# DLRM cross tower, one core: another order of the start-up transfers, picks and low weights

## The diff under test

SyncE issues tile 1's transfers in another order: the right operand of group 3 and left 0 first, the mix pieces, then groups 0 and 1 among the other lefts. The places at which ScalarE takes them, and the places of the transposes of tiles 1 and 2, move with them. TensorE's pick of group 2 for tile 0 goes ahead of the first contraction, followed by one matmul of no use to the result. The low weights are made on VectorE ahead of the first product instead of at the start of step 1, and the dense copy and the first high weights move to the front of ScalarE's program.

```diff
--- before.py
+++ after.py
@@ -96,11 +96,11 @@
 
 
 
-START_RIGHT = {(1, 3): (1, 6), (1, 0): (1, 8), (1, 2): (1, 9), (1, 1): (1, 10), (2, 0): (1, 13), (2, 1): (1, 14)}
-START_ROWS = {1: (0, 3), 2: (1, 5)}
+START_RIGHT = {(1, 3): (1, 8), (1, 2): (1, 9), (1, 0): (1, 10), (1, 1): (1, 4), (2, 0): (1, 13), (2, 1): (1, 14)}
+START_ROWS = {1: (0, 2), 2: (1, 10)}
 START_RELU0 = {0: (0, NP0), 1: (1, 14)}
 
-PICKED = {2: (0, 1), NGX: (1, 5), NGX + 1: (1, 5), NGX + 2: (1, 1), NGX + 3: (1, 1)}
+PICKED = {NGX: (1, 5), NGX + 1: (1, 5), NGX + 2: (1, 1), NGX + 3: (1, 1)}
 WARM = 3
 
 
@@ -345,19 +345,18 @@
             put_left(sp, 0, NA - 1)
             sp.wait_ge(x_saved, 16 * QUARTERS * 2)
             double_x(sp, 1)
-            put_right_x(sp, 1, 0)
-            for a in (0, 1):
-                put_left(sp, 1, a)
-            put_right_x(sp, 1, 1)
-            for a in (2, 3, 4):
-                put_left(sp, 1, a)
+            put_right_x(sp, 1, 3)
+            put_left(sp, 1, 0)
             for b in range(NBX):
                 put_left_mix(sp, 1, b)
-            put_right_x(sp, 1, 3)
             sp.wait_ge(x_doubled, 16)
             for b in range(NBX):
                 put_right_mix(sp, 1, b)
-            put_left(sp, 1, NA - 1)
+            put_right_x(sp, 1, 0)
+            put_left(sp, 1, 1)
+            put_right_x(sp, 1, 1)
+            for a in range(2, NA):
+                put_left(sp, 1, a)
 
             for s in range(TILES):
                 if s:
@@ -532,14 +531,16 @@
                 nc.tensor.matmul(acc1[:], ident[:], h_in[:, 0, :], start=True, stop=True)
             pe.wait_ge(picks_in, 32)
             pe.wait_ge(x_first_in, 16)
-            for g in (0, 1, 3):
+            for g in (0, 1, 3, 2):
                 pick_x(g)
+
+            nc.tensor.matmul(acc1[:], ident[:], h_in[:, 0, :], start=True, stop=True)
             pe.wait_ge(w_sum, 1)
             for n in range((TILES + 1) * NP + LOW_LAG):
                 s, j = at(n)
                 for g in range(NG):
                     if PICKED.get(g) == (s, j):
-                        (pick_x if g < NGX else pick_y)(g)
+                        pick_y(g)
                 if present(s, j):
                     if (s, j) == at(NP):
                         pe.wait_ge(w_his, 2)
@@ -584,9 +585,6 @@
             nc.vector.memset(right_sb[3 * P // 4:, RIGHT.index(("x", "mix")), :], 0.0).then_inc(padded, 1)
             nc.vector.memset(h_in[:, 0, :], 0.0).then_inc(zeroed, 1)
             nc.vector.memset(top1[:, 0, :], 0.0).then_inc(top_zeroed, 1)
-            dve.wait_ge(zeroed, 1)
-            dve.wait_ge(dense_t, 1)
-            nc.vector.tensor_copy(h_in[0:DENSE, 0, :], acc0[0:DENSE, :]).then_inc(dense_c, 1)
 
             def transpose(t):
                 dve.wait_ge(gathered[t], 16 * GATHERS)
@@ -600,12 +598,11 @@
             dve.wait_ge(w0_in, 16)
             nc.vector.tensor_tensor(w_full[:, 0:N0], w0_s[:, 0], w0_s[:, 1], ALU.add).then_inc(w_sum, 1)
 
-            def low_weights():
-                dve.wait_ge(w_his, 2)
-                nc.vector.tensor_tensor(w_lo[:, N0S:], w1_s, w_hi[:, N0S:].bitcast(F32), ALU.subtract) \
-                    .then_inc(w_los, 1)
-                nc.vector.tensor_tensor(w_lo[:, 0:N0S], w_full[:, N0 - N0S:N0], w_hi[:, 0:N0S].bitcast(F32),
-                                        ALU.subtract).then_inc(w_los, 1)
+            dve.wait_ge(w_his, 1)
+            nc.vector.tensor_tensor(w_lo[:, 0:N0S], w_full[:, N0 - N0S:N0], w_hi[:, 0:N0S].bitcast(F32),
+                                    ALU.subtract).then_inc(w_los, 1)
+            dve.wait_ge(w_his, 2)
+            nc.vector.tensor_tensor(w_lo[:, N0S:], w1_s, w_hi[:, N0S:].bitcast(F32), ALU.subtract).then_inc(w_los, 1)
 
             def sum_over_k(src, pair, dst):
                 return nc.vector.tensor_reduce(dst[:, 2 * pair * PART:2 * (pair + 1) * PART],
@@ -662,14 +659,12 @@
             dve.wait_ge(padded, 2)
 
             dve.wait_ge(w_sum, 1)
+            dve.wait_ge(w_los, 2)
             for n in range((TILES + 1) * NP + DVE_LATE):
                 s, j = at(n)
                 for t in (s + 1, s + 2):
                     if 1 <= t < TILES and rows_place(t) == (s, j):
                         transpose(t)
-                if n == NP:
-                    low_weights()
-                    dve.wait_ge(w_los, 2)
                 if present(s, j):
                     multiply(s, j)
                 if present(*at(n - DVE_LATE)) and kind(*at(n - DVE_LATE)) == "D":
@@ -735,11 +730,14 @@
                 nc.scalar.activation(by_sample(z[:, t % 2, :]), by_k(acc1[:]), ACT.Relu, bias=bias1[:]) \
                     .then_inc(z_ready, 1)
 
+            act.wait_ge(zeroed, 1)
+            act.wait_ge(dense_t, 1)
+            nc.scalar.copy(h_in[0:DENSE, 0, :], acc0[0:DENSE, :]).then_inc(dense_c, 1)
+            act.wait_ge(w_sum, 1)
+            nc.scalar.copy(w_hi[:, 0:N0S], w_full[:, N0 - N0S:N0]).then_inc(w_his, 1)
             act.wait_ge(x_saved, 16 * QUARTERS)
             put_left(act, 0, 0)
             put_left(act, 0, 2)
-            act.wait_ge(w_sum, 1)
-            nc.scalar.copy(w_hi[:, 0:N0S], w_full[:, N0 - N0S:N0]).then_inc(w_his, 1)
             act.wait_ge(w1_in, 16)
             nc.scalar.copy(w_hi[:, N0S:], w1_s).then_inc(w_his, 1)
             act.wait_ge(bias_in, 16 * 2)
```

## What the kernel has to compute

```python
e = jnp.stack([tbl_0[ids[:, 0]], ..., tbl_47[ids[:, 47]]], axis=1)      # 512 x 48 x 32
x0 = jnp.transpose(x, (0, 2, 1)); xk = x0                               # x is e
for i, (W, b) in enumerate(((W0, b0), (W1, b1))):
    fv = xk.shape[2]                                                    # 48, then 64
    cross = jnp.einsum('bkf,bkg->bkfg', x0, xk).reshape(x.shape[0], K, F * fv)
    z = jax.nn.relu(jnp.einsum('bkc,cd->bkd', cross, W) + b)            # 128 outputs
    if i != 1:
        xk, direct = jnp.split(z, 2, axis=2)
    else:
        direct = z
    results.append(direct)
out = jnp.concatenate(results, axis=2).sum(axis=1)
...
h = jnp.concatenate([z, dense_ctx], axis=1)
h = jnp.maximum(h @ W_top1 + b_top1, 0.0)
h = jnp.maximum(h @ W_top2 + b_top2, 0.0)
y = h @ W_top3
```

## The kernel as it stood

| what | value |
|---|---|
| median of 3 runs | 879.44 us (879.0 to 879.65) |
| profiled execution | 879.39 us, span 877.3 us |
| PE busy | 851.9 us (97%) |
| DVE busy | 821.4 us (94%) |
| POOL busy | 759.0 us (87%) |
| ACT busy | 599.7 us (68%) |
| chain that ended last | PE 90%, POOL 4%, DMA 3% |

### One profiled run, no edit

The page is one execution under the profiler, slowest core; times in us unless marked ns, Lnnn a source line. Parts: engine busy times, 40 slices in busy tenths (PEclk is TensorE's granted clock), DMA queues, the critical chain, the costliest instruction groups (busy, mean ns, idle before and its releaser), DMA issues.

```text
span 877.3 us, 10102 instructions
## 1 busy us (share of the span) xinstructions
PE 851.9 (97%) x2971; PEld 559.7 (64%) x2971; DVE 821.4 (94%) x744; ACT 599.7 (68%) x734; POOL 759.0 (87%) x451
## 2 busy tenths in 40 slices
PE   3889999999999999999999999999999999999998
PEld 1356666666666666666666666666666666666664
DVE  2779999999999999999999999999999999999990
ACT  1258667777776777777767777676777767777752
POOL 6579999999999999999999999999999998877751
PEclk9989999999999999999999999999999999999999
DMA  6865767775675656667656666766566676655200
GB/s 170 209 173 140 191 190 191 185 197 167 176 189 155 168 157 176 176 168 192 168 148 165 173 167 176 192 176 156 146 176 187 156 192 178 159 154 150 54 1 0
DMA packets 130704, 141.33 MB, mean 161 GB/s; under 512 B 64358, under 2 KB 67686, under 8 KB 130207
## 3 DMA queue, kind: packets, MB, share of 16 engines
q1 hardware_dynamic: 122617, 136.91, 57.8%
q0 software_dynamic: 6144, 3.16, 2.5%
q10 hardware_dynamic: 1888, 0.62, 0.3%
HBM read 133.42 MB, written 10.26 MB: 164 GB/s over the span
## 4 chain that ended last, share of the span: by engine, by line
PE 90%; POOL 4%; DMA 3%; SPq 1%; issue 1%; ACT 0%; DVE 0%; ACTq 0%; DVEq 0%
PE acc L483 30%; PE acc L497 19%; PE acc L508 19%; PE acc L498 18%; POOL prod_lo L432 3%; PE acc L493 3%; POOL rows L424 2%; PE right L560 1%; DMA left<-x_dram 1%; DMA x_dram<-x_sb 1%; DMA right_sb<-x_dram 1%; SPq L287 0%; DMA rows<-in_tables,idx 0%; PE pprod L568 0%; PE acc L568 0%
## 5 line engine op out<-in xcount | busy, mean ns | idle before, releaser
L432 POOL TENSOR_TENSOR prod_lo<-prod,prod_hi 128x1024 fp32r<-128x1024 f32 x253 | 574.4, 2285 | 61.8 <-ACT prod_hi L712 59.6
L654 DVE TENSOR_TENSOR prod<-right,left 128x1024 f32<-128x1024 f32 x417 | 489.0, 1207 | 15.9 <-DMA left<-x_dram 8.0
L712 ACT CAST prod_hi<-prod 128x1024 fp32r<-128x1024 f32 x253 | 254.8, 1008 | 135.0 <-DVE prod L654 134.9
L483 PE MATMUL acc<-prod,w_full 128*128 128x512 f32 x656 | 309.5, 595 | 2.9 <-DVE prod L654 1.7
L497 PE MATMUL acc<-prod_hi,w_hi 128*128 128x512 f32 x733 | 303.2, 414 | 4.9 <-ACT prod_hi L712 4.9
L508 PE MATMUL acc<-prod_lo,w_hi 128*128 128x512 f32 x733 | 294.1, 480 | 0.7 <-POOL prod_lo L432 0.7
L498 PE MATMUL acc<-prod_hi,w_lo 128*128 128x512 f32 x733 | 288.9, 394 | 0.0
L424 POOL DMA_INDIRECT rows<-in_tables,idx x192 | 183.9, 958 | 36.2 <-issue 28.2
L508 PEld LDWEIGHTS acc<-prod_lo,w_hi 128*128 128x128 f32 x733 | 138.6, 189 | 88.6 <-issue 68.6
L483 PEld LDWEIGHTS acc<-prod,w_full 128*128 128x128 f32 x656 | 123.7, 189 | 99.8 <-issue 84.6
L497 PEld LDWEIGHTS acc<-prod_hi,w_hi 128*128 128x128 f32 x733 | 138.3, 189 | 57.6 <-ACT prod_hi L712 16.1
(11 more groups left out here) (40 smaller groups left out, 93.3 us busy)
## 6 DMA issues: line engine op xcount, KB each, us to landing
left<-x_dram SPq DMA_DIRECT2D x190, 256.0 KB, 5.1
right_sb<-y_dram SPq DMA_DIRECT2D x124, 256.0 KB, 4.3
right_sb<-x_dram SPq DMA_DIRECT2D x93, 256.0 KB, 4.4
left<-x_dram SPq DMA_DIRECT2D x96, 80.0 KB
right_sb<-x_mix SPq DMA_DIRECT2D x93, 80.0 KB
y_dram<-y SPq DMA_DIRECT2D x31, 128.0 KB, 2.3
rows<-in_tables,idx POOLq DMA_INDIRECT x192, 4.0
x_dram<-x_sb SPq DMA_DIRECT2D x124, 24.0 KB
```

The source lines that it names most:

```text
L432: nc.gpsimd.tensor_tensor(prod_lo[:, n % SPLIT_RING, some], prod[:, RING_NO[s, j] % RING, some], prod_hi[:, n % SPLIT_RING, some].bitcast( ...
L483: last = nc.tensor.matmul(acc, w_full[:, 2 * n + e, :], prod[:, RING_NO[s, j] % RING, e, :], start=(starts(s, j) and e == 0), stop=(final( ...
L654: nc.vector.tensor_tensor(prod[:, n % RING], r, two, ALU.mult).then_inc(multiplied, 1)
L712: nc.scalar.copy(prod_hi[:, n % SPLIT_RING, some], src).then_inc(hi_ready, 1)
```

## Expected

The prediction took GpSimd as the chain from 52.70 to 87.18 us and TensorE from 87 us on. Its terms, 2.4 + 4.7 - 1.2, summed to a 5.9 us gain; it forecast 873.5 us, range 870.5 to 876.8.

## On the chip

The edit hardly moved the run time (-0.4%).

| | median | range |
|---|---|---|
| kernel before, 7 runs | 878.68 us | 878.31 to 879.65 |
| changed kernel, 7 runs | 876.07 us | 873.16 to 876.55 |

The ratio is 0.996, with a 95% interval of 0.9948 to 0.9972: faster by 0.4%, or 3.5 us, by the ratio; the medians differ by 2.6 us. The forecast was 873.5 us, in a range of 870.5 to 876.8, and the median lies inside it, near its upper end. The profiled execution took 876.07 us with a span of 874.0 us, 3.3 us less than before's 877.3.

A forecast was written before the change was run, and what follows sets the result against it.

The forecast's parts named there:

- the second stretch: Step 1's first products and GpSimd's supply of low parts: third low part up to 4.7 us earlier, perhaps 1.2 given back.
- the 4.7 us: TensorE's idle time (4.71 us) for high parts made after ScalarE's late operand: GpSimd's third low part up to 4.7 us earlier.
- The 1.2 us that were to be given back: Transfers of the mix and left 1 still share full queues; product 4, fed at about 44 us, gives back perhaps 1.2 us.
- a shift ahead of 87 us: From 87 us on TensorE is the chain, so a shift of everything before should reach the end almost whole.
- an earlier y: Tile 0's products on TensorE up to layer 0's first y: 1.1 + 1.7 - 0.4 = 2.4 us earlier than 36.27.
- 1.1 for the pick moved out of the way: The fourth pick, 1.12 us, leaves TensorE's row of contractions before the first y.
- 1.7 for a clock that would no longer fall: From 24.5 to 28.0 us four matmul records took about 1.7 us more than at 2.4 GHz; an extra matmul bridges the idle.
- 0.4 for the low weights: Most low weights fit VectorE's 7.10 us idle before its first product at 23.17; 0.4 us of delay allowed.
- The prediction's two terms: At the start: 2.4 us from y coming earlier, and 4.7 - 1.2 us from the late right operand's removed wait.

## Review

### Why the prediction was right in direction and too high in gain

**The main cause of the gain.** The kernel became 0.4% faster (ratio 0.996, interval 0.9948 to 0.9972) because ScalarE no longer waits for a late transfer ahead of the high parts that GpSimd and TensorE live on. Before, the right operand of group 3 came behind ten other operand transfers of tile 1 in SyncE's list; it was issued at 40.48 us and landed at 45.94, as the chain of the kernel before shows:

```profile
40.48 5.46 DMA right_sb<-x_dram
45.94 0.02 issue
45.97 0.03 ACT right L703
```

ScalarE waited 4.30 us for it, no high parts were made in that time, and GpSimd, whose work sets the chain from its third low part at 52.70 us until about 87 us, idled 3.39 us. With it in front, GpSimd's second low part follows the first directly and its third starts at 49.57 instead of 52.70. TensorE takes over the chain 3.18 us earlier, and the span is 3.3 us shorter. With only the order of the transfers and the places of the takes and transposes changed, the kernel took 874.86 us (0.9963 of before, 0.9951 to 0.9976); with all of these left as before and only the rest of the change made, it took 878.6 us (1.0003, 0.9995 to 1.0012).

Two things can free GpSimd's second low part from that wait: a transfer that comes in time, or a take that stands behind the high part that GpSimd needs. Each does it without the other. With the new order of transfers ScalarE's old places for the takes do as well as the new (874.44 us, 0.9952), and so do the old places of the transposes (874.1 us, 0.9949). With the old order of transfers the new places bring 876.16 us (0.9974), 2.4 us less than with the old places too, since a high part and one more product then come ahead of the wait and not behind it; the wait itself stays, at 5.25 us, and the third low part starts at 50.62. That median is the changed kernel's, 876.07. What the order adds to the new places shows where the clock is high at the start: the changed kernel's fastest run took 873.16 us, and with the old order none of ten took less than 875.65. What is shown is thus the wait as the cause; how the 2.6 us of the medians divide between order and places is not. The order alone, with both kinds of places old, was not run.

**The step of the prediction that held.** It put the second stretch, the removed wait for the late operand less what full queues give back, at 4.7 - 1.2 = 3.5 us. In the changed kernel it took 12.8 us from y to the third low part (36.79 to 49.57); from before's y at 36.27 that would have led to 49.05, and it was 52.70, so the wait was worth 3.65 us. That the size came out is in part luck: the 4.7 us were TensorE's idle time, while GpSimd, which sets the chain, had idled 3.39 and 0.60 us, of which 0.35 stayed. That alone is 3.64 us. The 1.2 us that were to be given back by full queues and a late product 4 are not seen: VectorE went into that product at 46.89 us without idle time. The step that a shift ahead of 87 us reaches the end whole held as well: 3.13 us at the third low part, 3.18 at the takeover, 3.3 at the end.

**The step that failed.** The prediction counted 2.4 us for an earlier y: 1.1 for the pick moved out of the way, 1.7 for a clock that would no longer fall, less 0.4 for the low weights. In the profiled execution, whose time is the median, y came 0.5 us later. The term that failed is the 1.7 us for the clock. The clock fell all the same, within the stretch of 22 to 24 us, while TensorE was busy with the picks for 2.00 of 2.00 us; the extra matmul that was to bridge the idle time came after the fall, took 2.08 us at the low level and held up a first product that had been ready at about 24.7. Its own time was not in the sum. The assumption that busy means fast was wrong for this stretch. The other two terms, 1.1 - 0.4 = 0.7 us for the pick and the low weights, were about right where the clock stayed up: y came at 34.08 us with the old picks and low weights, and at 33.60 and 33.40 in two kernels with the new ones. With 3.65 - 0.5 in place of 3.5 + 2.4 the sum gives 3.1 us, which is what the third low part shows.

**Why some runs came in at the forecast.** Where the clock did not fall, the earlier y was there: with the same picks and contractions and only the transposes put back, y came at 33.60, 2.7 us ahead of before's, the third low part at 46.23, 6.5 us ahead, and the span was 6.7 us shorter. There the two savings did add up. The changed kernel's one run at a clock of 1.000 took 873.16 us, three tenths from the forecast. But at that clock it is no merit of the picks, the extra matmul or the early low weights: the kernel with none of them took 873.13 to 873.30 us in its three runs at 1.000. Which clock a run gets at the start changes from run to run, so that a run at the forecast is luck. Whether those three steps help where the clock falls is not shown: without them the single run at 0.994 took 878.11 us, against 876.07 for the changed kernel's.

**Why it was not visible before.** The kernel before was held by the late transfer and not by y, so that an early y bought nothing. With the transfers of the changed kernel put back in the old order, y came at 33.40 with the clock at its upper level, and the third low part started only at 50.62, released by a transfer that landed at 47.52. The prediction's two terms lie on parallel paths: an earlier y could count only because, and as far as, the wait for the transfer had gone. Besides, before's TensorE idled 4.71 us up to 47.64, and ran the stretch from there to 51.2 us at 0.50; of 35 runs of before timed beside the experiments none had a mean clock above 0.996.

**What stays open.** Whether the extra matmul should go: without it the kernel took 875.25 us (0.9966, 0.9953 to 0.9978), which the ratios don't tell from the changed kernel, but y and the third low part came 1.29 us earlier in its profile, and at a mean clock of 0.996 its four runs took 874.73 to 875.56 us against 876.47 to 876.55. Why the clock falls in some executions and not in others was not tried. Idle time alone does not decide it: with only the order and the places changed, TensorE idled 1.01 us ahead of its first contraction and the clock stayed up, while in the changed kernel it fell without such a gap. The profiles do show that the executions part before the picks begin. The three warm-up matmuls ahead of the picks are the same in all kernels; here they are in the changed kernel, where the clock fell, and then in the one with the old order of transfers, where it stayed up:

```profile
14.68 5.15 PE L531 MATMUL acc<-h_in,ident 128*128 128x512 f32 x6 [9.92 <-DVE x_sb L593]
```

```profile
14.37 4.59 PE L532 MATMUL acc<-h_in,ident 128*128 128x512 f32 x6 [9.34 <-DVE x_sb L594]
```

In the three profiles in which the clock stayed up through the start they took 4.47 to 4.59 us, and in the five in which it fell 4.68 to 5.46 us. So the difference seems to be there before anything that the change moved on TensorE, which speaks against the picks and the extra matmul as its cause, though eight profiles do not prove it. The Trainium skill, "TensorE: Matmul & The Clock Gate", Part 1, says that the number of slow matmuls of the same kernel differs between runs, by where the kernel starts against a free-running monitor. The spread of the mean clock from 0.994 to 1.000 over seven runs of one kernel agrees with that; no run here shows the monitor itself. The same section gives idleness as what brings the lower level. Here TensorE had been busy from 14.68 us on but for 0.27 us when the clock fell, and the measurement decides.

### What to carry to other kernels

When an in-order queue feeds a start-up phase, write the transfers in the order of first use: here one operand behind ten others held three engines. Where the queue can't be changed, an engine in order should ask for a late operand as late as it can. Before adding two savings, ask whether they lie on one path; where one wait hides the other, as the late operand hid the early y here, only the path that ends later counts, and the gain of the other appears only after that wait is gone. A matmul put in to keep the clock up has its own price on the path (1.13 us at the upper level, 2.08 at the lower). And a run-to-run spread that goes with the granted clock means that the medians of few runs should be read by clock.

### What the runs showed of the hardware

TensorE's clock fell to the 1.2 GHz level while the engine was busy without a gap (2.00 of 2.00 us from 22 to 24 us, a mean of 0.70 there and 0.50 behind), with fp32 matmuls on 48 rows. In an execution of the kernel with only the transposes put back, whose picks and contractions are the same, it did not fall, and the span was 3.4 us shorter; the changed kernel's own seven runs differ by as much, 873.16 to 876.55 us. With late transfers on the path the clock at the start matters less: with the old order of transfers and the new places, y came as early as 33.40 us and the third low part still waited for a landing at 47.52, and the ten runs lie within 1.4 us, 875.65 to 877.01 us.
